# A second home for odd adjacency tiles, and a step order computed from other durations

### What is the reference?

```python
def reference(x, adj, ...):
    # _L0_gnn_ref: first S=25 neighbours of each row, maximum over their features
    scores = where(A != 0, -arange(N), -inf)
    vals, idx = top_k(scores, 25)
    feats = where(vals > -inf, X[idx], -inf)
    agg = feats.max(axis=2)
    agg = where(degree <= 25, maximum(agg, 0.0), agg)
    x = x + relu(concat([X, agg]) @ W + b)               # X = layernorm(x)
    # _L0_ffn_ref: 8 experts, the best 2 of each node, exact gelu
    x = x + sum_e w[:, e] * (gelu(n @ W1[e] + b1[e]) @ W2[e] + b2[e])
    # _L1_gnn_ref: 8 heads of 16, scores masked by adj, softmax, Wo
    x = x + softmax(where(adj > 0, q @ k.T / 4, -1e9)) @ v @ Wo + bo
    # _L1_ffn_ref: 6 experts of three 128x128 layers, the best 2 of each node
    x = x + sum_top2 w * (relu(relu(n @ w1 + b1) @ w2 + b2) @ w3 + b3)
    return x
```

### What does the change do?

Tiles 1, 3 and 5 of the adjacency are loaded into `aside`, the first 4 KB per partition of the buffer `parts`, each behind the `find` of the tile before in the same home (tile 1 behind the store of the second projection, `sp` 1). Tiles 0, 2, 4, 6 and 7 stay in `adj_sb`. The first write of the second experts (`u1` 0) waits for `find` of tile 5, as `parts` is also their buffer. The step durations of the scheduler take other values, a transfer's start is held behind the issue of the transfers before it on SyncE, and `scatter` is placed behind `gather` 1 in the full turns. What is computed stays as it was.

```diff
@@ -54,6 +54,7 @@
 
 
 CLASS_SLOTS = (8, 16)
+ASIDE = (1, 3, 5)
 GROUPS = [(qh, g) for qh in range(2) for g in range(2)]
 BANKS = {"A": 2, "H": 2, "Y": 2}
 
@@ -69,9 +70,9 @@
     "finb": [("PE", 0.5)], "finc": [("DVE", 0.9)], "projt": [("PE", 0.5), ("ACT", 0.6)], "projm": [("PE", 1.0)],
     "proja": [("DVE", 1.5)], "t1": [("PE", 1.0), ("ACT", 1.2)], "r1": [("PE", 1.8), ("ACT", 1.4)],
     "lg1": [("PE", 2.0)], "u1": [("PE", 0.87), ("ACT", 0.7)], "u2": [("PE", 0.87), ("ACT", 0.7)],
-    "y1": [("PE", 1.0)], "acc1": [("DVE", 1.25)], "rank": [("PE", 2.5)], "dest": [("DVE", 6.0)],
-    "xs": [("SP", 5.0)], "xT": [("PE", 0.5), ("ACT", 0.7)], "up": [("PE", 1.3), ("ACT", 0.7)], "ut": [("PE", 0.5), ("ACT", 1.3)], "dn": [("PE", 1.0)],
-    "ye": [("ACT", 0.7)], "ys": [("SP", 5.0)], "scatter": [("POOL", 24.0)], "collect": [("POOL", 12.0)],
+    "y1": [("PE", 1.0)], "acc1": [("DVE", 1.25)], "rank": [("PE", 0.6)], "dest": [("DVE", 9.3)],
+    "xs": [("SP", 5.0)], "xT": [("PE", 0.5), ("ACT", 0.7)], "up": [("PE", 1.05), ("ACT", 0.7)], "ut": [("PE", 0.5), ("ACT", 1.3)], "dn": [("PE", 0.95)],
+    "ye": [("ACT", 0.7)], "ys": [("SP", 5.0)], "scatter": [("POOL", 23.0)], "collect": [("POOL", 10.8)],
     "mix": [("DVE", 2.4)], "load_x": [("SP", 14.0)], "again": [("SP", 6.0)], "store_x": [("SP", 4.0)], "load_adj": [("SP", 5.0)],
     "deg": [("ACT", 1.9)], "class": [("PE", 0.1), ("ACT", 0.6)], "store": [("SP", 3.0)], "load_w": [("SP", 40.0)],
     "bias": [("PE", 0.3), ("DVE", 0.3)],
@@ -80,7 +81,8 @@
 EXPERTS = ("xT", "up", "ut", "dn", "u1", "u2", "y1")
 ON_POOL = ("gather", "scatter", "collect")
 LEAD = {"xT": 20.0, "up": 20.0, "ut": 20.0, "dn": 20.0}
-LANDING = 3.0
+LANDING = 4.0
+ISSUE = {"stack": 5.5, "mc": 1.5, "load_w": 12.0}
 EAGER = {"scatter": 3.0, "collect": 3.0, "acc1": 3.0, "find": 2.0, "pmax": 2.0, "s": 1.2}
 
 
@@ -90,7 +92,7 @@
     if k == "find":
         return [("DVE", 11.2 if step[1] == 0 else 6.0 if step[1] < 3 else 3.3)]
     if k == "gather":
-        return [("POOL", 37.0 if step[1] == 0 else 24.0 if step[1] < 3 else 12.0)]
+        return [("POOL", 34.5 if step[1] == 0 else 22.5 if step[1] < 3 else 11.0)]
     if k == "pmax":
         return [("DVE", 5.0 if step[1] == 0 else 3.5 if step[1] < 3 else 2.2)]
     if k == "ln":
@@ -175,7 +177,14 @@
         p.threads.append([("again",)])
         p.gate(("again",), ("gT",) if near else None)
         p.threads.append([("pmax", t) for t in range(TILES)])
-        p.chain([k for t in range(TILES) for k in (("load_adj", t), ("deg", t), ("class", t), ("find", t))])
+        p.threads.append([("load_adj", t) for t in range(TILES)])
+        p.chain([k for t in range(TILES) for k in (("deg", t), ("class", t), ("find", t))])
+        for t in range(TILES):
+            p.gate(("deg", t), ("load_adj", t))
+            home = [o for o in range(t) if (o in ASIDE) == (t in ASIDE)]
+            p.gate(("load_adj", t), ("find", home[-1]) if home else ("sp", 1) if t in ASIDE and unit else None)
+        if att:
+            p.gate(("u1", 0), ("find", ASIDE[-1]))
         p.gate(("find", 0), ("shift",))
         for t in range(TILES):
             p.gate(("gather", t), ("find", t), ("pmax", t - 2) if t >= 2 else None)
@@ -244,7 +253,7 @@
         p.threads.append([("gather", t) for t in range(TILES)])
     if near:
         p.threads.append([("scatter",), ("collect", 0), ("collect", 1)])
-        p.gate(("scatter",), ("dest",))
+        p.gate(("scatter",), ("dest",), ("gather", 1) if att and load else None)
         p.gate(("collect", 0), ("pmax", TILES - 2) if load else None)
         for q in range(QUADS):
             p.gate(("xs", q), ("scatter",), ("xT", q - 2) if q >= 2 else last_av)
@@ -312,10 +321,11 @@
                     now = max(now, ended_bank[key])
         clock, at = dict(free_at), None
         for engine, long in course(step):
-            begin = now if engine == "SP" else max(now, clock[engine])
+            begin = max(now, clock[engine])
             if at is None or step[0] == "s":
                 at = begin
-            now = clock[engine] = begin + long
+            now = begin + long
+            clock[engine] = begin + ISSUE.get(step[0], 0.7) if engine == "SP" else now
         return at - EAGER.get(step[0], 2.0 if course(step)[0][0] == "DVE" else 0.0), now, clock, mine
 
     ended_bank = {}
@@ -380,7 +390,7 @@
     if k == "store_x":
         return [("tab", step, 16)]
     if k == "load_adj":
-        return [("adj", step, 16)]
+        return [(f"adj{int(step[1] in ASIDE)}", step, 16)]
     if k == "load_mask":
         return [("adjm", step, 16)]
     if k == "mask":
@@ -613,6 +623,8 @@
         bias_of = mparts[:, :, :].rearrange("p k n -> p (k n)").bitcast(F32).rearrange("p (k n) -> p k n", k=PARTS)
         XF = XB
         parts_words = parts[:, :, :].rearrange("p k n -> p (k n)").bitcast(F32)
+        aside = parts_words[:, 0:NODES].bitcast(I32)
+        adjacency = [aside if t in ASIDE else adj_sb[:, :] for t in range(TILES)]
         XQ = parts_words[:, 0:NODES].rearrange("p (t c) -> p t c", c=C)
         HE = parts_words.rearrange("p (k n) -> p k n", n=HALF)
         rest = tmp
@@ -640,7 +652,7 @@
             "var": "variance_ready", "sq": "deviation_ready", "xn0": "normed_input_ready",
             "xn": "normed_ready", "x1": "gnn_done", "xin": "x_loaded",
             "took": "residual_taken", "xrow": "normed_input_back", "resx": "residual_loaded", "tab": "table_stored",
-            "adj": "adjacency_loaded", "adjf": "adjacency_used",
+            "adj0": "adjacency_loaded0", "adj1": "adjacency_loaded1", "adjf": "adjacency_used",
             "adjm": "mask_adjacency_loaded", "adjmf": "mask_adjacency_used",
             "idx": "slot_indices_ready", "gat0": "neighbours_fetched0", "gat1": "neighbours_fetched1",
             "dg": "degree_excess_ready", "cat": "degree_class_ready", "aggr": "aggregate_ready", "q1": "first_part_ready",
@@ -831,8 +843,12 @@
                                      XR).then_inc(S["tab"], 16)
                     elif kind == "load_adj":
                         t = step[1]
-                        sp.wait_ge(*at(ps, turn, "adjf", ("find", t - 1) if t >= 1 else None))
-                        sp.dma_start(adj_sb[:, :], adj_v[b + 3, t, :, :]).then_inc(S["adj"], 16)
+                        home = [o for o in range(t) if (o in ASIDE) == (t in ASIDE)]
+                        if home or t not in ASIDE:
+                            sp.wait_ge(*at(ps, turn, "adjf", ("find", home[-1]) if home else None))
+                        elif ps.unit:
+                            sp.wait_ge(*at(ps, turn, "pd", ("sp", 1)))
+                        sp.dma_start(adjacency[t], adj_v[b + 3, t, :, :]).then_inc(S[f"adj{int(t in ASIDE)}"], 16)
                     elif kind == "load_mask":
                         t = step[1]
                         sp.wait_ge(*at(ps, turn, "adjmf", ("mask", t - 1) if t >= 1 else None))
@@ -1017,8 +1033,8 @@
                 dve.wait_ge(*at(ps, turn, "cat", ("class", t)))
                 held_by(dve, dve_pad[:, 2:3])
                 which = dve.value_load(degree_class[0:1, t:t + 1], min_val=0, max_val=2)
-                dve.wait_ge(*at(ps, turn, "adj", ("load_adj", t)))
-                dve.scalar_tensor_tensor(out=score[:, :], in0=adj_sb[:, :], scalar=0,
+                dve.wait_ge(*at(ps, turn, f"adj{int(t in ASIDE)}", ("load_adj", t)))
+                dve.scalar_tensor_tensor(out=score[:, :], in0=adjacency[t], scalar=0,
                                          in1=countdown[:, :], op0=ALU.not_equal,
                                          op1=ALU.mult).then_inc(S["adjf"], 1)
                 settle(dve.memset(tp[:, few:TOP], 0.0))
@@ -1405,8 +1421,8 @@
                     if kind == "deg":
 
                         t = step[1]
-                        act.wait_ge(*at(ps, turn, "adj", ("load_adj", t)))
-                        act.activation(edges[:, :], adj_sb[:, :], ACT.Abs, accum_out=degree[:, :])
+                        act.wait_ge(*at(ps, turn, f"adj{int(t in ASIDE)}", ("load_adj", t)))
+                        act.activation(edges[:, :], adjacency[t], ACT.Abs, accum_out=degree[:, :])
                         act.drain()
                         for i in range(2):
                             ins = act.activation(excess[:, i:i + 1], degree[:, :], ACT.Relu, bias=less[:, i:i + 1])
@@ -1506,7 +1522,9 @@
                         j = step[1]
                         hf, e = ORDER1[j]
                         act.wait_ge(*is_full(ps, turn, step))
-                        if (kind, j) == ("u1", 0) and ps.unit:
+                        if (kind, j) == ("u1", 0) and ps.load:
+                            act.wait_ge(*at(ps, turn, "adjf", ("find", ASIDE[-1])))
+                        elif (kind, j) == ("u1", 0) and ps.unit:
                             act.wait_ge(*at(ps, turn, "pd", ("sp", 1)))
                         k, col = (j % 2, EB1) if kind == "u1" else (2, EB2)
```

### Where does the old version spend its time?

One profiled execution on the slowest core, in us unless ns is written; L12 is line 12 of the kernel. 1 busy time (PEld: TensorE's weight loads), 2 busy tenths in 40 slices (PEclk: granted clock), 3 DMA queues, 4 the chain that ended last, 5 costly groups with the idle time before them and its releaser, 6 DMA issues.

```text
span 3019.7 us, 46125 instructions
## 1 busy us (share of the span) xinstructions
PE 2140.1 (71%) x13857; PEld 1222.8 (40%) x13857; DVE 1792.6 (59%) x5240; ACT 1351.5 (45%) x2490; POOL 1116.7 (37%) x1207
## 2 busy tenths in 40 slices
PE   0012622868689777888688856988689979887796
PEld 0011511534345434544355424554355445443343
DVE  5335156877478746875578646875587357427503
ACT  1102511536455645455455634465455435542263
POOL 3747647545632373137512653237512200200000
PEclk9985855879889988999799987989899979988797
DMA  5635836644742466225722484235622221121000
GB/s 167 80 62 98 84 84 132 106 98 76 116 73 66 94 96 107 53 84 97 117 50 86 83 122 57 57 98 95 111 46 61 50 56 42 52 47 31 22 1 7
DMA packets 177922, 231.20 MB, mean 77 GB/s; under 512 B 27327, under 2 KB 123996, under 8 KB 177628
## 3 DMA queue, kind: packets, MB, share of 16 engines
q0 software_dynamic: 33536, 68.75, 22.1%
q1 hardware_dynamic: 144092, 159.02, 18.6%
HBM read 183.76 MB, written 43.52 MB: 75 GB/s over the span
## 4 chain that ended last, share of the span: by engine, by line
DVE 37%; PE 26%; issue 18%; DVEq 5%; DMA 5%; POOL 4%; ACT 2%; SPq 2%; POOLq 0%; ACTq 0%
DVE tmp L1337 15%; PE PY L1705 5%; PE PA L1691 5%; PE PA L1694 5%; DVE G L1053 3%; POOL G L903 3%; DVE res_f L1238 2%; DVEq L971 2%; DMA HB<-xs_dram 2%; PE PA L1670 2%; DVE score L1021 2%; DMA adj_sb<-in_adj 1%; DVE top L1025 1%; SPq L855 1%; PE PH L1642 1%
## 5 line engine op out<-in xcount | busy, mean ns | idle before, releaser
L903 POOL DMA_INDIRECT G<-table,slot_idx x792 | 819.9, 1035 | 262.0 <-issue 258.9
L1491 ACT ACTIVATE HB<-PA 128x1024 f32<-128x1024 f32 x512 | 500.1, 1022 | 404.5 <-PE PA L1694 386.8
L1337 DVE CUSTOM_DVE_ANT_0 tmp<-PA,mask 128x1024 bf16<-128x1024 f32 x512 | 626.5, 1224 | 90.9 <-issue 90.8
L1691 PE MATMUL PA<-QS,KS 99*128 99x512 bf16 x1024 | 418.6, 409 | 57.8 <-ACT HB L1491 20.0
L1670 PE MATMUL PA<-KS,QS 96*128 96x512 bf16 x1024 | 342.6, 424 | 156.6 <-DVE MX L1337 99.8
L747 POOL TENSOR_TENSOR pool_pad<-pool_pad 1x1 f32<-1x1 f32 x143 | 28.0, 205 | 1123.3 <-DMA ys_dram<-HB 445.9
L1694 PE MATMUL PA<-identb,mask 128*128 128x128 bf16 x4096 | 422.1, 228 | 0.0
L1694 PEld LDWEIGHTS PA<-identb,mask 128*128 128x128 bf16 x4096 | 337.4, 103 | 141.1 <-issue 30.4
L1705 PE MATMUL PY<-HB,VS 128*32 128x512 f32 x2048 | 289.7, 640 | 1.1 <-ACT HB L1491 1.1
L743 DVE MEMSET dve_pad<- 1x1 f32 x668 | 39.3, 59 | 370.7 <-DMA G<-table,slot_idx 177.8
L1473 ACT ACTIVATE HB<-PH,mparts 128x128 f32<-128x128 f32 x736 | 210.2, 369 | 92.5 <-PE PH L1649 91.9
(11 more groups left out here) (197 smaller groups left out, 3073.9 us busy)
## 6 DMA issues: line engine op xcount, KB each, us to landing
adj_sb<-in_adj SPq DMA_DIRECT2D x64, 512.0 KB
adjm<-in_adj SPq DMA_DIRECT2D x64, 512.0 KB
G<-table,slot_idx POOLq DMA_INDIRECT x792
HB<-xs_dram SPq DMA_DIRECT2D x48, 256.0 KB, 6.0
ys_dram<-HB SPq DMA_DIRECT2D x48, 256.0 KB, 2.6
parts_dram<-parts SPq DMA_DIRECT2D x16, 768.0 KB
QS<-parts_dram SPq DMA_DIRECT2D x96, 128.0 KB, 4.6
KS<-parts_dram SPq DMA_DIRECT2D x96, 128.0 KB, 6.7
```

What stands on the lines that cost most here:

```text
L903: pool.indirect_dma_start(G[:, t % 2, s, :], None, table, bass.IndirectOffsetOnAxis(slot_idx[:, t, s:s + 1], axis=0), bounds_check=ROWS - ...
L1337: ins = dve.tensor_tensor_reduce(out=junk, in0=psum(ps, step)[:, :], in1=mask[:, t, :], scale=1.0, scalar=LOWEST, op0=ALU.add, op1=ALU.max ...
L1491: act.activation(HB[:, kc % 2, 2 * pr:2 * pr + 2, :], psum(ps, key)[:, :].rearrange("p (h q) -> p h q", h=2), ACT.Exp, scale=float(D) ** - ...
L1691: pe.matmul(o, KS[0:SROWS + PARTS, h, kc * P:(kc + 1) * P], QS[0:SROWS + PARTS, h, half[qh]], start=True, stop=False)
```

### How fast was the old version?

| | before |
|---|---|
| median of 3 runs | 3017.85 us |
| profiled execution, its own time | 3021.74 us |
| span of the profiled execution | 3019.7 us |
| mean granted TensorE clock | 0.869 of full speed |
| PE busy | 2140.1 us (71%) |
| DVE busy | 1792.6 us (59%) |
| ACT busy | 1351.5 us (45%) |
| POOL busy | 1116.7 us (37%) |
| chain that ended last | DVE 37%, PE 26%, issue 18%, DVEq 5%, DMA 5%, POOL 4% |

### What was expected?

The prediction took the fixed step order, where one waiting engine holds up other graphs' steps, to bound the kernel. A gain of 8 us in each of four full turns made 3018 - 32 = 2986 us, range 2935 to 3036 us.

### Did it help?

The edit saved 2.4% of the run time.

The changed kernel takes 2944.72 us (median of 4 runs, 2942.22 to 2947.32), the kernel before on the same chip 3016.16 us. The ratio is 0.9763 (95% interval 0.9746 to 0.978), a gain of 71 us. That lies inside the range of 2935 to 3036 us, but it is more than twice the 32 us that the sum gave.

A forecast was written before the change was run, and what follows sets the result against it.

The forecast's parts named there:

- the 32 us that the sum gave: Over the four full turns: a third of the two search gaps, 8 us each turn, nothing for filling and draining.
- What bounds a turn: In a full turn no engine is full (TensorE busy 263.20 us of 322.00); an engine's wait holds all steps behind it.
- the 24.4 us of the search: Tile search: 9.79 us issue ahead of tile 5 and 14.58 us load of tile 6, both coverable by earlier loads.
- 8 us a turn: In each of four full turns, a third of the 24.4 us comes back; TensorE and VectorE must still interlock.
- The reorder taken as scatter: On every engine, new durations reorder steps; effect taken both ways, as neighbouring turns of equal work differ by only 3 us.
- The rival: Scatter behind second gather delays sorted-row transposes 7.1 us in five turns, no load gain: 3054 us; chance of slower 0.27.

### Why the gain was twice the forecast, and came from elsewhere

The main cause of the 71 us is the new order of steps on VectorE and GpSimd, not loads that come earlier. Two moves in that order carry most of it. The search and reduction of the last tile, tile 7, leave the middle of the routed experts, and GpSimd's long gathers go ahead of the scatter, so that their reductions come earlier. With nothing but these moves made by hand in the kernel before, with one buffer and the old scheduling rules, the kernel took 2973.92 us against 3031.6 us on that chip (ratio 0.9814, 0.9752 to 0.9877); the change has 0.9763. The tile 7 part alone gave 0.9954 (0.9933 to 0.9974), the gather part alone 0.9877 (0.9816 to 0.9938). That the forecast of 32 us had the right direction was luck: the part that it counted, the second home, made the kernel no faster by itself.

Stretches below are those of the second full turn: the attention stretch runs from the first attention matmul to the first transpose of rows sorted for the experts, the expert stretch from there to the last `up` matmul.

- **What bounds a turn.** The prediction held that a fixed order bounds it, in which one engine that waits holds up steps of other graphs. That stood: VectorE did the same work before and after (1792.6 and 1791.8 us), and the time moved with the places of its steps. The Trainium skill says in "TensorE: Matmul & The Clock Gate", section "Architectural detail: the array is 16× 32×32, not 1× 128×128", that VectorE and ScalarE take their queues strictly in order. The trace agrees: VectorE stood 9.79 us ahead of one reduction with later steps queued behind it.
- **The step that failed first: the 24.4 us of the search.** The prediction took a 9.79 us stretch of "issue" on the chain and a 14.58 us load as two gaps that a second buffer would cover. VectorE's timeline ends the first with the DMA of gathered rows: the reduction of tile 1 waited for a gather that ran behind the scatter. The load of the next tile landed only 3 us later. So neither wait alone was the gap: with that reduction moved behind a later find in the kernel before, the find after the gap began 131 us into the turn, as it had (129 us), and the ratio was 1.0074 (1.0057 to 1.0092). Of the 14.58 us ScalarE stood only the last 6.96. The chain's word "issue" only says that the engine named there had no releaser that the chain saw.
- **The place of the gain.** The prediction counted 8 us a turn in the attention stretch, where the search lies, in four full turns, and nothing elsewhere. That stretch is 164.00 us before and after. The load wait shrank, but VectorE waits 10.41 us there again, now for the rows of tile 2. The four full turns lost 50.7 us, in the expert stretch for the most part, and the turns before and behind them 23.5 us. With the one reduction that waits for tile 2 moved behind the last find the kernel took 2938.54 us (ratio 0.9678, 0.9657 to 0.9699), and without the gate on the scatter 2916.1 us (0.9641, 0.9615 to 0.9666), with an attention stretch of 155.80 us.
- **The second home.** With the second home alone the ratio is 1.0027 (1.0013 to 1.0041), with an attention stretch of 171.3 us, longer and not shorter. With all tiles in one buffer and the other parts of the change kept, it is 0.978 (0.9753 to 0.9807), although ScalarE then waits 250.8 us for loads, more than the 227.7 us of before. Waits of an engine that has slack were counted as time. Two things the second home does bring. With the order of the changed kernel held step by step, one buffer gives 0.9818 (0.9797 to 0.9839): some 16 us are lost, all ahead of the first attention, and none in the full turns. And with it the scheduler put the find of the last tile ahead of the experts in every order that was run; without the scatter gate it makes the difference between 0.9641 and 0.9821.
- **The reorder taken as scatter.** This was the dearest step. The prediction put the new order at zero on average, because neighbouring turns differ by only 3 us. But these turns run the same order; their difference says nothing of another one. The reorder without the second home brought some 66 us (ratio 0.978), nearly the whole gain. The gate alone gave 0.9847 (0.9787 to 0.9907), the SyncE queue rule alone 0.9855 (0.9794 to 0.9917), the new durations alone 0.9898 (0.9879 to 0.9917). The first shortened the attention stretch only (155.8 us), the second the expert stretch only (104.9 us), and together, with the second home and the old durations, they gave 0.9718 (0.9688 to 0.9748), about their sum. The new durations on top of them brought nothing (0.9763); why is not shown.
- **Why tile 7's place costs so much.** Put back into the middle of the experts in the changed kernel, its steps stretched the expert stretch from 102.1 to 111.3 us and took the ratio to 0.9866 (0.9836 to 0.9896), for 1.5 us more of VectorE work. Only its gather and reduction late: 107.6 us. With the class early and the rest late: 109.8 us. In the second half of that stretch TensorE is busy 50.00 us of 51.10 in the changed kernel and VectorE 43.61 us, so that a step which comes there has little idle time to go into; that this is the whole of the cost is argued from these rows and not shown by itself. TensorE also ran at a lower mean granted clock in the stretched version (0.90 against 0.95) and was busy 4.5 us longer (98.52 against 93.99 us, 474 matmuls against 473); whether that is a cause or follows from the waits is open. In all eight kernels with the find of tile 7 late, the expert stretch and the rest of the turn together took 156 to 162 us; in eleven of the twelve with it early, 147 to 156 us. The twelfth is the second home alone, with 158.5 us: there the reductions of five tiles still come in the expert stretch, the last 234 us into the turn, as in the kernel before (242 us); in the changed kernel four do, the last at 208 us.
- **The fourth full turn** became 23.0 us shorter (346.2 to 323.2). VectorE stood 12.02 us there ahead of one reduction, while a tile with more neighbours than in other graphs was gathered. With tile 7 early alone that turn took 336.1 us, with the gathers early alone 328.1 us, with both 322.6 us: both places are at work.
- **The rival** was a scatter behind the second gather that makes the sorted rows late. TensorE's wait for them fell from 57.1 to 29.0 us instead. The gate does cost time within the change (0.9763 with it, 0.9641 without), but in good part through the reduction that now waits for rows in the attention stretch (0.9678 with it moved).

Open is the last fifth of the gain, some 0.005 of the time, which the moves by hand do not give; the interval of that run (0.9752 to 0.9877) holds the 0.9763 of the change, so it may be noise.

### What carries over to other kernels?

Where engines work through one fixed order of many stages, a change of that order is a change in its own right: price the places of single steps, above all of those that make an in-order engine wait for a DMA while another engine needs its next result, and not only the waits that the change was made for. Before a stretch of "issue" in the chain is given a cause, read the waiting engine's own timeline around it. When a change comes in parts, run each part alone and the whole without it: here one part of the change held back 0.012 of the time, and the kernel without it is the fastest of all that ran.

### What did the runs show that was not expected?

The reduction of one 8-neighbour tile, moved with its gather by about 25 us within the expert stretch of the changed kernel, cost 5.5 us in the second full turn (102.1 to 107.6 us) and 2 to 5 us in the others, more than the step's own instructions take: such a reduction took 1.19 + 0.35 us on VectorE in the trace of the kernel before. And an engine's total wait on a cause can move against the time: VectorE's waits for gathered rows over the whole run rose with the change from

```profile
DVE dve_pad L743 <- DMA G<-table,slot_idx: 177.8, 26, 19.2
```

before to

```profile
DVE dve_pad L755 <- DMA G<-table,slot_idx: 219.5, 27, 21.4
```

after, while the kernel became 71 us faster: the total does not say how much of such waiting holds up the time.
